# Attention's diagonals on GpSimd, its scaled sums earlier in that engine's order, and early loads for the node GRU

### What is the reference?

```python
def _gat_head(h, node_adj, edge_adj, W, a):
    hW = h @ W
    ...
    att = jnp.where(edge_adj > 0, e_plus[None, :], NEG_INF)
    att = jnp.where(edge_adj < 0, e_minus[None, :], att)
    att = jax.nn.softmax(att, axis=1)
    return att * edge_adj @ hW
node_adj_norm = node_adj.at[idx, idx].add(-dn)      # diagonal set to zero
edge_adj_norm = edge_adj.at[idx, idx].add(-de)
...
edge_support = edge_support / HEADS
node_output = _gru_cell(edge_support, h, node_Wih, node_Whh, node_bih, node_bhh)
return de[:, None] * edge_output + dn[:, None] * node_output
```

### Which lines change?

Three things are changed. The diagonals of all tiles but the first are set by GpSimd with `affine_select`, in place of two VectorE operations a tile. In GpSimd's order `thrice` (the scaled sums that VectorE inverts) stands ahead of the addition of the heads, where it stood behind it and behind one more mask. The node GRU's inputs get their rooms in buffers that outlive attention (`ebc` and `row`, free after the last row scores), and all but the last group of the attention output are loaded by the same block that stores it; the fallback becomes part of that block, so that one block falls away.

```diff
+        ebc = sb("ebc", [P, HEADS * N])
+        row = sb("row", [P, 2 * N])
+        kept = [ebc[:, i * N:(i + 1) * N] for i in range(HEADS)]
...
+        def node_loads(sp):
+
+            sp.dma_start(node_wih, t_in["node_WihT"]).then_inc(s_node_w, 16)
+            sp.dma_start(node_whh, t_in["node_WhhT"]).then_inc(s_node_w, 16)
...
+            for q in range(NT // 4):
+                c = slice(q * 512, (q + 1) * 512)
+                for to, of in ((kept[1], xT_dram), (node_x, x_dram), (kept[2], edge_dram)):
+                    sp.dma_start(to[:, c], of[:, c]).then_inc(s_grp[q], 16)
+
+        def node_support(sp, groups):
+            for q in groups:
+                c = slice(q * 512, (q + 1) * 512)
+                sp.dma_start(kept[0][:, c], sup_dram[:, c]).then_inc(s_grp[q], 16)
...
                     def row_ready(dve, t, h):
                         if h == 0:
-                            dve.wait_ge(s_rz, t + 1)
+                            if isinstance(t, int) and t < 2:
+                                dve.wait_ge(s_rz, t + 1)
+                            else:
+                                dve.wait_ge(s_rzp, t - 1)
...
+                    def pool_row_diagonal(pool, t, u):
+
+                        pool.wait_ge(s_mask, (t + 1) * MASKS)
+                        d = row[:, u * N + t * P:u * N + (t + 1) * P]
+                        nc.gpsimd.affine_select(out=d, in_=d, compare_op=ALU.not_equal, fill=1.0, base=0, pattern=[[-1, P]],
+                                                channel_multiplier=1).then_inc(s_rzp, 1)
+
+                    def pool_clear_diagonal(pool, t, u):
+
+                        pool.wait_ge(s_at[u], (t - u) * 8 + 16)
+                        d = blk[u][:, t * P:(t + 1) * P]
+                        nc.gpsimd.affine_select(out=d, in_=d, compare_op=ALU.not_equal, fill=0.0, base=0, pattern=[[-1, P]],
+                                                channel_multiplier=1).then_inc(s_adzp, 1)
...
                     blocks(sp, load, start=2)
+                    sp.wait_ge(s_nm, HEADS * NT)
+                    node_loads(sp)
+                    sp.wait_ge(s_eout, 16 * (NT - 4))
+                    node_support(sp, range(NT // 4 - 1))
                     for u in range(2):
                         store(NT - 2 + u, u)
-                    sp.wait_ge(s_eout, 16 * NT)
...
-                        if q == 0:
-                            dve.wait_ge(s_adz, t + 1)
+                        if q == 0 and isinstance(t, int) and t == 0:
+                            dve.wait_ge(s_adz, 1)
+                        elif q == 0:
+                            dve.wait_ge(s_adzp, t)
...
-                            if q == 0 and left >= 2:
-                                row_diagonal(dve, t + 2, u)
...
-                            if q == 4 and left:
-                                clear_diagonal(t + 1, 1 - u, (t + 1 - (1 - u)) * 8 + 16)
...
                         for m in range(MASKS):
+                            if m == 2 and left:
+                                thrice(pool, t + 1, 1 - u)
+                            if m == 1 and left:
+                                pool_clear_diagonal(pool, t + 1, 1 - u)
                             if m == 2 and t >= 1:
                                 add_heads(t - 1)
                             if left >= 3:
                                 pool.wait_ge(s_nm, (t + 2) * HEADS + (m + 1) // 2)
                                 row_mask(pool, t + 3, 1 - u, m)
-                            if left and m == 2:
-                                thrice(pool, t + 1, 1 - u)
+                        if left >= 3:
+                            pool_row_diagonal(pool, t + 3, 1 - u)
...
-            with ExitStack() as cl:
+            def signed_path():
...
                     @block.sync
                     def _(sp):
-                        for q in range(GROUPS):
-                            c = slice(q * 512, (q + 1) * 512)
-                            for to, kept in ((es, sup_dram), (hidT, xT_dram), (x, x_dram), (edgeT, edge_dram)):
-                                sp.dma_start(to[:, c], kept[:, c]).then_inc(s_grp[q], 16)
...
+                        sp.wait_ge(s_last_es, 64)
+                        node_support(sp, [GROUPS - 1])
```

More of the change, by code:

```diff
@@ L176, in build @@
         UC = 2 * HEADS * PARTS
+        ebc = sb("ebc", [P, HEADS * N])
+        row = sb("row", [P, 2 * N])
+        kept = [ebc[:, i * N:(i + 1) * N] for i in range(HEADS)]
+        node_x = row[:, 0:N]
+        node_small = row[:, N:2 * N]
+        node_wih, node_whh = node_small[:, 0:384], node_small[:, 384:768]
+        node_braw, node_bias = node_small[:, 768:774], node_small[:, 776:780]
+        s_grp = [nc.alloc_semaphore(name=f"node_in{q}") for q in range(NT // 4)]
+        s_node_w, s_last_es = nc.alloc_semaphore(name="node_weights_in"), nc.alloc_semaphore(name="gat_es_last_out")
+        def node_loads(sp):
+            sp.dma_start(node_wih, t_in["node_WihT"]).then_inc(s_node_w, 16)
+            sp.dma_start(node_whh, t_in["node_WhhT"]).then_inc(s_node_w, 16)
+            sp.dma_start(node_braw, t_in["node_b"].rearrange("a (k p) -> p (a k)", p=P),
+                         allow_slow_non_contiguous=True).then_inc(s_node_w, 16)
+            for q in range(NT // 4):
[6 more added lines that the diff above has]
+                sp.dma_start(kept[0][:, c], sup_dram[:, c]).then_inc(s_grp[q], 16)
         c1 = ExitStack()
         hW = sb("hW", [P, NT * HEADS * D], c=c1)
-        ebc = sb("ebc", [P, HEADS * N], c=c1)
-        row = sb("row", [P, 2 * N], c=c1)
         prow = sb("prow", [P, N], BF16, c=c1)
@@ L1163, in store @@
                         sp.wait_ge(s_es, t + 1)
-                        sp.dma_start(sup_dram[:, bass.ts(t, P)], es[:, :]).then_inc(s_eout, 16)
+                        late = isinstance(t, int) and t >= NT - 4
+                        sp.dma_start(sup_dram[:, bass.ts(t, P)], es[:, :]).then_inc(s_last_es if late else s_eout, 16)
                     def load(t, u, left):
@@ L1277, in scale_sum @@
                         if h == HEADS - 1:
-                            wait_from(act, s_eout, t * 16)
+                            if isinstance(t, int) and t > NT - 4:
+                                act.wait_ge(s_last_es, (t - (NT - 4)) * 16)
+                            else:
+                                wait_from(act, s_eout, t * 16)
                         nc.scalar.activation(es_parts[h], ps[:, 6 + u, h * D:(h + 1) * D], ACT.Copy,
@@ L1310, in attend_gpsimd @@
                         row_mask(pool, 2, 0, m)
+                    pool_row_diagonal(pool, 2, 0)
                     def body(t, u, left):
@@ L1375, in build, with each_tile @@
                 PER = 2 + 13 * HEADS - 1
-                def each_tile(eng, body, after=None):
+                def each_tile(eng, body, after=None, before=None):
                     with only_if_signed(eng, True):
+                        if before is not None:
+                            before()
                         body(0)
@@ L1383, in each_tile @@
                             after()
[L1385 to L1450, removed]
-                                link(nc.vector.scalar_tensor_tensor(out=score[:, :], in0=srow[:, :], scalar=0.0,
-                                                                    in1=pb[:, :], op0=ALU.is_gt, op1=ALU.mult))
-                                link(nc.vector.tensor_tensor(score[:, :], score[:, :], qb[:, :], ALU.add))
-                                link(nc.vector.tensor_scalar(qb[:, :], srow[:, :], 0.0, -BIG, ALU.is_equal, ALU.mult))
-                                link(nc.vector.tensor_tensor(score[:, :], score[:, :], qb[:, :], ALU.add))
-                                link(nc.vector.tensor_reduce(nmax[:, :], score[:, :], AX_X, ALU.max))
-                                nc.vector.tensor_scalar(nmax[:, :], nmax[:, :], -BIG / 2, -1.0, ALU.max,
-                                                        ALU.mult).then_inc(s_nm, 1)
-                                dve.wait_ge(s_nm, t * HEADS + h + 1)
-                                nc.vector.tensor_scalar(mdiag[:, :], ident[:, :], nmax[:, 0:1], None,
-                                                        ALU.mult).then_inc(s_dg, 1)
-                                dve.wait_ge(s_den, t * HEADS + h + 1)
-                                dj = dcol[:, h * NT:(h + 1) * NT].rearrange("p (j a) -> p j a", a=1)
-                                qj = esc[:, (HEADS + h) * NT:(HEADS + h + 1) * NT].rearrange("p (j a) -> p j a", a=1)
-                                link(nc.vector.scalar_tensor_tensor(out=s3, in0=b3, scalar=0.0,
-                                                                    in1=dj.broadcast_to([P, NT, P]), op0=ALU.is_gt,
-                                                                    op1=ALU.mult))
-                                link(nc.vector.tensor_tensor(s3, s3, qj.broadcast_to([P, NT, P]), ALU.add))
```

(170 more changed lines are left out.)

7 lines of the change are left out of this document (1 added, 6 removed).

### What does the profiler show before the change?

How to read it: one execution, slowest core, us unless ns; L and a number is a source line. 1 busy time by engine, 2 the same in 40 slices (tenths; PEclk the granted TensorE clock), 3 DMA queues, 4 the chain that set the end, 5 groups by cost and what they waited for, 6 DMA issues and landing times. The chain is left out here.

```text
span 2627.6 us, 51804 instructions
## 1 busy us (share of the span) xinstructions
PE 2455.5 (93%) x21389; PEld 2238.0 (85%) x21389; DVE 1609.9 (61%) x2394; ACT 1203.2 (46%) x1373; POOL 741.8 (28%) x920
## 2 busy tenths in 40 slices
PE   4889989999699999999999997879999999999999
PEld 3789969998399999999999997479999994447999
DVE  5884333335799999999999993734445550003433
ACT  4664140002678888888888883445443210000000
POOL 1553000003456656656656630640000000000000
PEclk8899989999899999999999998989999999999999
DMA  9594656677433443443343331357878877887885
GB/s 371 218 343 180 251 230 257 255 259 281 164 139 132 164 159 131 154 169 130 142 181 131 134 128 42 131 206 244 274 253 286 304 295 293 312 300 283 301 305 186
DMA packets 115237, 572.74 MB, mean 218 GB/s; under 512 B 9856, under 2 KB 68768, under 8 KB 84768
## 3 DMA queue, kind: packets, MB, share of 16 engines
q1 hardware_dynamic: 110496, 568.81, 59.3%
q10 hardware_dynamic: 4608, 2.10, 0.3%
HBM read 535.08 MB, written 35.80 MB: 217 GB/s over the span
## 5 line engine op out<-in xcount | busy, mean ns | idle before, releaser
L1247 PE MATMUL banks<-hW,region 128*128 128x128 f32 x6144 | 770.3, 279 | 0.0
L1247 PEld LDWEIGHTS banks<-hW,region 128*128 128x128 f32 x6144 | 717.7, 192 | 0.0
L898 POOL TENSOR_SCALAR row<-row 128x1024 f32<-128x1024 f32 x128 | 358.7, 2811 | 518.4 <-DMA row<-in_adj_dram 498.3
L1194 DVE SCALAR_TENSOR_TENSOR region<-banks,region 128x1024 f32<-128x1024 f32 x384 | 452.1, 1216 | 30.7 <-ACT banks L1287 22.1
L1287 ACT ACTIVATE banks<-banks 128x1024 f32<-128x1024 f32 x384 | 382.1, 1007 | 104.5 <-PE banks L1237 102.7
L866 DVE CUSTOM_DVE_ANT_0 region<-row,ebc 128x4096 f32<-128x4096 f32 x96 | 426.4, 4441 | 0.5 <-DMA ebc<-e_spill 0.4
L876 ACT ACTIVATE region<-region,stats 128x4096 f32<-128x4096 f32 x96 | 355.5, 3703 | 0.0
L1741 PE MATMUL banks<-xw_ones,wgt 128*128 128x129 f32 x2048 | 253.4, 276 | 11.8 <-DVE wgt L2023 11.8
L1237 PE MATMUL banks<-mrow,prow 128*128 128x128 bf16 x3072 | 234.8, 219 | 22.3 <-DVE region L1194 20.9
L1741 PEld LDWEIGHTS banks<-xw_ones,wgt 128*128 128x128 f32 x2048 | 238.5, 191 | 17.0 <-DVE wgt L2023 15.5
L1789 PE MATMUL banks<-xw_ones,blk 128*128 128x128 f32 x2048 | 228.9, 275 | 0.0
(11 more groups left out here) (267 smaller groups left out, 2626.7 us busy)
## 6 DMA issues: line engine op xcount, KB each, us to landing
blk<-in_adjT_blk_dram SPq DMA_DIRECT2D x64, 2048.0 KB, 8.1
region<-in_adjT_blk_dram SPq DMA_DIRECT2D x58, 2048.0 KB, 8.0
row<-in_adj_dram SPq DMA_DIRECT2D x32, 2048.0 KB, 9.5
blk<-in_adj_dram SPq DMA_DIRECT2D x32, 2048.0 KB, 7.9
ebc<-in_adjT_blk_dram SPq DMA_DIRECT2D x27, 2048.0 KB, 7.9
cos_spill<-expd SPq DMA_DIRECT2D x48, 512.0 KB, 4.1
mirror<-cos_spill SPq DMA_DIRECT2D x48, 512.0 KB, 6.9
row<-in_adjT_blk_dram SPq DMA_DIRECT2D x7, 2048.0 KB, 9.2
```

The source lines that it names most:

```text
L898: nc.gpsimd.tensor_scalar(piece, piece, 0.0, None, ALU.is_equal).then_inc(s_mask, 1)
L1194: nc.vector.scalar_tensor_tensor(out=wgt[q % WGT][:, :], in0=ps[:, 2 * (q % BANKS):2 * (q % BANKS) + 2, :] .rearrange("p a c -> p (a c)"), ...
L1247: last = nc.tensor.matmul(ps[:, 6 + u, h * D:(h + 1) * D], wgt[q % WGT][:, k * P:(k + 1) * P], hW[:, (j * HEADS + h) * D:(j * HEADS + h + ...
```

### What were the times without the change?

| what | before |
| --- | --- |
| median time of 3 runs | 2627.21 us (2626.86 to 2630.42) |
| profiled execution: its time / its span | 2629.46 us / 2627.6 us |
| TensorE busy / VectorE busy / GpSimd busy, of the span | 2455.5 us / 1609.9 us / 741.8 us |
| attention's weighted sums (L1247) and exponents (L1237) on TensorE | 770.3 us + 234.8 us |
| matmuls in 40 us, mean of the nineteen stretches from 760 to 1520 us (7851 in all) | 413.2 |
| row diagonal on VectorE (L857), 700 to 1650 us | 8.4 us in 30, mean 282 ns |
| `affine_select` of 128 x 128 f32 on GpSimd (L278), at the kernel's start | 0.292 us |
| GpSimd's addition of two heads (L1305) for the last tile, VectorE idle | 0.45 us |
| granted TensorE clock, 1560 to 1600 us / 1630 to 1660 us | 1.00 / 0.70 of full speed |

### What happened to the run time?

The kernel now needs 1.3% less time.

The changed kernel takes 2593.47 us (median of 4 runs, 2592.26 to 2594.90) against 2627.85 us (2626.86 to 2630.42): 34.4 us less, a ratio of 0.9868 with a 95% interval of 0.9853 to 0.9883.

The account below looks back on a forecast made before the run. The prediction took TensorE's own pace as attention's floor, with VectorE holding it off by about 2.1%. It summed 12 us in attention and 10 us at attention's end to 22 us, so 2605 us, range 2593 to 2617 us.

Parts of the forecast that it names:

- both terms of the sum: Gains forecast: 12 us in attention's tiles and 10 us at attention's end, together 22 us.
- TensorE's pace is the floor, VectorE holds it off it: In attention: 413.2 matmuls in 40 us against 422 at TensorE's own pace, about 2.1% of 760 us, or 16 us.
- VectorE loses 1.5 us a tile, more than it takes to reach the floor: Attention's tile: diagonals of 0.69 and 0.28 us and a 0.55 us wait leave VectorE; only 0.5 us separates it from TensorE's pace.
- 12 us of the 16 us that attention could give: In attention's tiles: 12 us gained of the 16 us by which VectorE holds TensorE off its pace.
- the discount for three bursts of row scores in a tile: In attention: 12 us counted instead of 16, because three bursts of row scores in each tile still block the weighting.
- 10 us from the passage: At attention's end, before the node GRU: 10 us of TensorE's 15.70 us idle time and the second group's wait go.
- the second group's wait: After attention's end: a wait of 2.93 us for the second group of loads, forecast to go mostly.
- The landing of the first loads: At attention's end: 6.2 us from the first load's issue to TensorE's start go, as the data are there already.
- What was priced at perhaps 2 us: At attention's end: a block less and no wait for the last store take off perhaps 2 us more.
- GpSimd has room for two selects: In attention: GpSimd has room for two selections of 0.29 us.
- the rival of a stretched select: In attention: waiting for a selection stretched by 3.1 us costs 66 us, giving 2683 us; slower by over 0.2%: chance 0.04.

### Why the prediction had the direction and the causes right and two sizes too small

The forecast was 2605 us, 22 us less than before, in a range from 2593 to 2617 us. The measured 2593.47 us, 34.4 us less, lies 0.5 us inside the fast end of that range: both terms of the sum were too small, and that the range still holds the time owes something to luck.

The main cause of the measured outcome: attention's tile was set by VectorE's work and waits, 28.39 us by its timeline, and is now set by TensorE's 27.61 us; that is 0.78 us in most of the 32 tiles and, in the traces, 21.0 us of the 37.1 us by which the spans differ (the medians differ by 34.4 us). Nearly all of the rest is TensorE's gap between attention and the node GRU, 15.7 us before and 4.3 us after, and 2.6 us in the GRU.

**TensorE's pace is the floor, VectorE holds it off it.** Right. Before, TensorE started 7803 matmuls in 760 us, after 8017, with 760.00 us busy. When five small operations, 0.98 us a tile, were added to the changed kernel's VectorE, the time rose by 11.8 us; with two, 0.39 us, it did not rise.

**VectorE loses 1.5 us a tile, more than it takes to reach the floor.** Right as a sum, with its parts mis-sized, and the sum owes that to luck. The diagonals were priced at 0.97 us by their durations and are 0.81 us from start to start; the wait was priced at 0.55 us and is 0.71 us with the slower start behind it. The two errors of 0.16 us cancel. What VectorE's tile lost in the end is 1.31 us, from 28.39 to 27.08 us, as other operations in it became 0.21 us longer. Before, the wait came about so, in GpSimd's timeline:

```profile
1045.04 3.74 POOL L1305 TENSOR_TENSOR es_sum<-es_sum,col 128x128 f32<-128x128 f32 x1
...
1049.28 2.77 POOL L898 TENSOR_SCALAR row<-row 128x1024 f32<-128x1024 f32 x1
1052.12 0.26 POOL L927 TENSOR_SCALAR stats<-stats 128x3 f32<-128x3 f32 x1
```

and in VectorE's:

```profile
1052.41 0.18 DVE L1202 RECIPROCAL stats<-stats 128x3 f32<-128x3 f32 x1 [0.55 <-POOL stats L927]
```

The scaling of the sums (L927) stood behind an addition that took 3.74 us and a mask of 2.77 us, and VectorE, which works in order, waited 0.55 us for it. After, the scaling ends at 1066.66 us, and the reciprocal runs at 1070.22 us without a wait. The two halves overlap: with the early sums alone the kernel took 2598.6 us and with GpSimd's diagonals alone 2608.1 us, against 2593.5 with both and 2617.3 with neither, all with the early loads. Of 23.8 us, the early sums alone give 18.7 and the diagonals alone 9.2, as each brings the tile most of the way from 28.48 to 27.61 us (27.74 and 27.85 us). The early sums were the larger half. Putting the block's diagonal alone back on VectorE cost nothing (2593.9 us): its 0.41 us fit into the 0.53 us that VectorE idles with the full change. The fit is tight: the row scores became 0.36 us longer there, and VectorE's tile was 27.68 us without idle time. So moving that diagonal buys slack and no time once the others are moved.

**12 us of the 16 us that attention could give.** The step that failed. The 16 us came from one 40-us stretch with 422 matmuls; the same count over nineteen such stretches after the change has a mean of 424.3 (8062 in all), so the distance to the floor was 20 us; by the tile it was 0.78 us and not the 0.5 us of the prediction. The stretch was also misread as one in which the row scores had ended. They started until 1564.2 us, in the view of their line:

```profile
L866 DVE CUSTOM_DVE_ANT_0 region<-row,ebc x96: 4408/4416/5160, 644.6 to 1564.2; 128x4096 f32<-128x4096 f32 x96
```

What did end in that stretch are GpSimd's masks, at 1538.5 us; whether they are what held TensorE back before was not tried. And the discount for three bursts of row scores in a tile was wrong: they are still there, 13.2 us a tile, and TensorE has no idle time in the 760 us. The term is 21 us.

**10 us from the passage.** Short by 4 us in the traces: 11.4 us in the gap and 2.6 us in the GRU, of these 2.2 us by the second group's wait. The landing of the first loads (6.2 us) goes as forecast. What was priced at perhaps 2 us, the block that falls away and the last store that is no longer waited for, is 15.70 - 4.28 - 6.2 = 5.2 us. The kernel with only the early loads and the missing block took 2617.3 us, 10.6 us less than before; its gap was 4.28 us too, and its attention 2.1 us longer than before. How the 5.2 us divide between the block and the store was not tried.

**GpSimd has room for two selects; the rival of a stretched select.** The stretch came, in the row's select: 2.53 us in the mean, 0.29 us alone. Nobody waited for it, since it is made most of a tile ahead, and GpSimd still waits 166 us for rows of `adj` between 830 and 1600 us. The block's select, 0.295 us, fell between the row scores.

**What stays open.** Attention began 2.1 us sooner in the profiled execution of after than in that of before, ahead of all that was changed there; no cause was found. In the profiles of the six other kernels, which differ from the full change only in attention, it began at 706.2 to 709.4 us, so a spread of that size needs no cause in the change. The kernel with the diagonals on GpSimd and the scaled sums late took 14.6 us more than the full change, of which the tiles explain 0.24 us each, about 7.5 us. Its profiled execution was 12.4 us above that of the full change, and 2.1 us of that lie ahead of attention, 9.2 us in it, 1.0 us in the GRU; the rest of the 14.6 us is spread between executions.

### What carries over to other kernels?

Where two engines are both 98% busy, add up the tile of each from start to start, waits included, over many tiles: the gain is what separates the larger sum from the other engine's pace, and two cures of the same sum don't add. A short wait in an in-order engine that is full costs its length and the restart behind it, in every tile, and may be had for nothing by reordering the engine that feeds it. Loads for the next stage go into buffers that the last tiles no longer need, where the DMA queues stand idle.

### What did the runs show of the hardware?

A short GpSimd instruction that starts while VectorE makes row scores (two inputs in SBUF) ends with them. After, in VectorE's timeline, and then in GpSimd's:

```profile
1043.83 4.42 DVE L894 CUSTOM_DVE_ANT_0 region<-row,ebc 128x4096 f32<-128x4096 f32 x1
...
1052.97 4.42 DVE L894 CUSTOM_DVE_ANT_0 region<-row,ebc 128x4096 f32<-128x4096 f32 x1
...
1062.12 4.42 DVE L894 CUSTOM_DVE_ANT_0 region<-row,ebc 128x4096 f32<-128x4096 f32 x1
```

```profile
1040.09 5.51 POOL L926 TENSOR_SCALAR row<-row 128x1024 f32<-128x1024 f32 x2
1045.75 2.65 POOL L932 TENSOR_SCALAR_AFFINE_SELECT row<-row 128x128 f32<-128x128 f32 x1
...
1060.86 0.29 POOL L939 TENSOR_SCALAR_AFFINE_SELECT region<-region 128x128 f32<-128x128 f32 x1
...
1064.00 2.66 POOL L969 TENSOR_SCALAR stats<-stats 128x3 f32<-128x3 f32 x1
```

The first and the last of these row scores end at 1048.25 and 1066.54 us, the select and the scaling at 1048.40 and 1066.66 us; the select at 1060.86 us, ahead of the scores, takes 0.29 us. A mask, 2.78 us long by itself, that began at 951.82 us, 0.13 us behind the start of row scores, ran until 2.64 us behind their end. The Trainium skill, SBUF — State Buffer, "Who interferes with whom", says that a VectorE instruction with two SBUF inputs and a GpSimd instruction that reads SBUF exclude each other, and that the one that comes second is blocked until the first ends. These rows agree.

The other way round they agree only in part, and there the measurement decides. The second of the two masks from 1040.09 us ran to 1045.60 us, 1.77 us into the row scores of 1043.83 us, and these took 4.42 us, no longer than those of 1052.97 us, beside which GpSimd ran nothing. A mask that runs on for longer does hold them. With the block's diagonal alone back on VectorE, in VectorE's timeline, and then in GpSimd's:

```profile
1045.58 4.69 DVE L894 CUSTOM_DVE_ANT_0 region<-row,ebc 128x4096 f32<-128x4096 f32 x1
...
1064.58 4.41 DVE L894 CUSTOM_DVE_ANT_0 region<-row,ebc 128x4096 f32<-128x4096 f32 x1
```

```profile
1042.21 5.51 POOL L926 TENSOR_SCALAR row<-row 128x1024 f32<-128x1024 f32 x2
...
1060.08 5.53 POOL L926 TENSOR_SCALAR row<-row 128x1024 f32<-128x1024 f32 x2 [7.24 <-DMA row<-in_adj_dram]
```

These masks end at 1047.72 and 1065.61 us, 2.14 and 1.03 us into the row scores. The first row scores end 2.55 us behind the mask; the second take their usual time. In the traces of all eight kernels, from 740 to 1540 us, the 282 row scores into which a mask ran for at most 1.88 us took 4.40 to 4.42 us, and the 159 into which one ran for longer ended 2.51 to 2.56 us behind it. Of these 159, 8 are from the kernel before, 11 from the one with the full change, 38 from the one with the early sums and both diagonals back, and 46 from the one with the block's diagonal back. So VectorE's own sum depends on where GpSimd's masks fall: the row scores cost 13.08 us a tile before and 13.57 us with that diagonal back.

The block's diagonal on VectorE, also with two SBUF inputs, depends on a mask on GpSimd just ahead of it. With the loads alone, VectorE and then GpSimd:

```profile
1069.24 1.00 DVE L110 SCALAR_TENSOR_TENSOR region<-ident,region 128x128 f32 x1
```

```profile
1069.06 5.53 POOL L923 TENSOR_SCALAR row<-row 128x1024 f32<-128x1024 f32 x2 [7.41 <-DMA row<-in_adj_dram]
```

With the early sums and the diagonals back on VectorE:

```profile
1059.74 0.28 DVE L110 SCALAR_TENSOR_TENSOR region<-ident,region 128x128 f32 x1
```

There the mask began at 1059.92 us, 0.18 us behind the diagonal, and the diagonal took 0.28 us; where the mask was 0.18 us ahead it took 1.00 us, much less than the mask's 2.77 us. So a part of what the early sums saved came in the diagonal, 0.61 us a tile before and 0.45 us with them, while the row scores rose from 13.08 to 13.44 us.

The Trainium skill, Perfetto Trace Analysis, "Optimizing Scalar/DVE Operations", warns of moving work between these two engines, as they share a read port, "so offloading operations between those two might not help". Here it helped where VectorE was over TensorE's pace: with the scaled sums late the moved diagonals brought 9.2 us. It brought nothing for the block's diagonal once VectorE was under that pace.
